# Theta and phi in plain fp32, two tiles at a time in half the columns of TensorE, and the output made in the loaded x

### What is the reference?

```python
# layer 0, per image
f = einsum('bni,bim->bnm', theta0(x), phi0(x)) / n
wy = w @ einsum('bnm,bmi->bni', f, g0(x)) + w_b
x1 = batchnorm(wy) * gamma + beta + x
# layer 1, per image; theta and phi have 32 channels, g has 128
theta = conv1x1(x1, theta_w, theta_b)            # 4096 queries
phi = maxpool2(conv1x1(x1, phi_w, phi_b))        # 1024 keys
attention = softmax(theta^T phi)
g = maxpool2(conv1x1(x1, g_w, g_b))              # 1024 values
out = gamma * (out_w @ (g @ attention^T) + out_b) + x1
```

### What was edited?

Theta and phi are made for two tiles at once: tile 2p in columns 0 to 63 of TensorE and tile 2p + 1 in columns 64 to 127, of one bank, with plain fp32 matmuls from unsplit x and an unsplit copy of y (`own_y_plain`, a second copy by ScalarE): 12 fp32 matmuls of 64 columns in the place of 12 split products (36 matmuls). The splits of the projection weights go. The first products all stand behind the variance product; the last image's stages have parts of y between them instead. Pooling, bias and low part of phi are taken of both tiles at once. The pooling of the far keys moves behind the low part of phi of pair 1, ahead of theta's low parts of tiles 2 and 3. The low part of y is made from the plain copy. x of the core's own tiles has a place of its own, is loaded once, and the output is made in it and stored from it: the second load and the waits on stores go. The biases stand in both halves of the partitions. The diff, cut to its core:

```diff
 
-PROJECTED = "ttttgggggggg"
+PROJECTED = "ttgggggggg"
 PROJECTIONS = [("tp" if kind == "t" else "g", PROJECTED[:i].count(kind)) for i, kind in enumerate(PROJECTED)]
 WEIGHT_X_STEP = ("g", 0)
 BANKS_P = 4
+PAIRS = NT // 2
 
...
-        sww_s = sb("sww", [P, KT, DV])
-        w1_parts = sb("w1_parts", [P, KT, 4 * D], F32R)
-        wy_parts = sb("wy_parts", [P, 4 * D], F32R)
-        wxh, wxl = sb("wxh", [P, C], F32R), sb("wxl", [P, C], F32R)
+        wy_s = sb("wy", [P, 2 * D])
+        x_own = sb("x_own", [P, NT, KT, CH])
+        y_plain = sb("y_plain", [P, NT, CH])
         junk = sb("junk", [P, KT, DV + U_W])
-        sw1_s, w32 = sb("sw1", [P, KT, W1]), sb("w32", [P, KT, W1])
...
 
         def bank(kind, p):
-            return B_TP + PROJECTIONS.index((kind, p)) % BANKS_P
-
-        def tp_bank(p):
-            return bank("tp", p)
+            return B_TP + (PROJECTIONS.index((kind, p)) + PAIRS) % BANKS_P
+
+        def tp_bank(pair):
+            return bank("tp", pair)
+
+        def theta_rows(p):
+
+            return slice(2 * D * (p % 2), 2 * D * (p % 2) + D)
+
+        def phi_rows(p):
+            return slice(2 * D * (p % 2) + D, 2 * D * (p % 2 + 1))
+
+        def hi_rows(p):
+
+            return slice(2 * D * (p % 2), 2 * D * (p % 2) + D)
+
+        def hi_copy_rows(p):
+            return slice(2 * D * (1 - p % 2), 2 * D * (1 - p % 2) + D)
+
+        def near(p):
+            return slice(p * PCH, (p + 1) * PCH)
...
 
-            for m in range(NT):
-
-                if m == 3:
-                    sp.wait_ge(keys_hi, 1)
-                    for rows, part in FAR:
-                        sp.dma_start(phi4[D:2 * D, part].bitcast(F32), key_h[rows].bitcast(F32)).then_inc(keys_second, 16)
+            def copy_theta(m):
+
                 sp.wait_ge(th_hi, m + 1)
-                sp.dma_start(theta4[2 * D:3 * D, m].bitcast(F32), theta4[0:D, m].bitcast(F32)).then_inc(th4[m], 16)
-
-            def load_xadd(t):
-
-                sp.dma_start(xadd[:, t % 2], x_v[:, :, t * CH:(t + 1) * CH]).then_inc(xadd_in[t % 2], 16)
-
-            load_xadd(0)
-            load_xadd(1)
+                sp.dma_start(theta4[hi_copy_rows(m), m].bitcast(F32), theta4[hi_rows(m), m].bitcast(F32)).then_inc(th4[m], 16)
+
+            copy_theta(0)
+            copy_theta(1)
+            sp.wait_ge(keys_hi, 1)
+            for rows, part in FAR:
+                sp.dma_start(phi4[D:2 * D, part].bitcast(F32), key_h[rows].bitcast(F32)).then_inc(keys_second, 16)
+            copy_theta(2)
+            copy_theta(3)
+
             for t in range(NT - 1):
                 for m in range(KT):
                     sp.wait_ge(y_ev, KT * t + m + 1)
-                    sp.dma_start(out_v[:, m, t * CH:(t + 1) * CH], ostage[:, m]).then_inc(stored[m], 16)
-                if t + 2 < NT:
-
-                    load_xadd(t + 2)
+                    sp.dma_start(out_v[:, m, t * CH:(t + 1) * CH], x_own[:, t, m]).then_inc(stored[m], 16)
             for h in range(2):
                 for m in range(KT):
                     sp.wait_ge(y_ev, KT * (NT - 1) + KT * h + m + 1)
-                    sp.dma_start(out_v[:, m, (NT - 1) * CH:][:, column_half(h)], ostage[:, m, column_half(h)]).then_inc(stored[m], 16)
+                    sp.dma_start(out_v[:, m, (NT - 1) * CH:][:, column_half(h)], x_own[:, NT - 1, m, column_half(h)]).then_inc(stored[m], 16)
...
-            def keys_out(p):
-
-                part = slice(p * PCH, (p + 1) * PCH)
-                pool.wait_ge(phi_hi, p + 1)
-                nc.gpsimd.tensor_scalar(phi4[0:D, part], phib[D:2 * D, p % 2], 1.0, 1.0, ALU.mult, ALU.mult).then_inc(phi_two, 1)
-                pool.wait_ge(phi_two, p + 1)
-                nc.gpsimd.tensor_tensor(phi4[2 * D:3 * D, part], phib[D:2 * D, p % 2], phi4[D:2 * D, part], ALU.subtract).then_inc(phi_lo, 1)
-                pool.wait_ge(phi_lo, p + 1)
+            def near_keys_out(pair):
+
+                pool.wait_ge(phi_hi, pair + 1)
+                for p in (2 * pair, 2 * pair + 1):
+                    nc.gpsimd.tensor_scalar(phi4[0:D, near(p)], phih[phi_rows(p), pair].bitcast(F32), 1.0, 1.0,
+                                            ALU.mult, ALU.mult).then_inc(phi_moved, 1)
+                    pool.wait_ge(phi_moved, 4 * pair + p % 2 + 1)
+                pool.wait_ge(phi_lo, pair + 1)
+                for p in (2 * pair, 2 * pair + 1):
+                    nc.gpsimd.tensor_scalar(phi4[2 * D:3 * D, near(p)], phil[phi_rows(p), pair], 1.0, 1.0,
+                                            ALU.mult, ALU.mult).then_inc(phi_moved, 1)
+                    pool.wait_ge(phi_moved, 4 * pair + 2 + p % 2 + 1)
 
             def far_keys_out():
 
-                pool.wait_ge(keys_biased, 1)
+                pool.wait_ge(keys_hi, 1)
                 for j, (rows, part) in enumerate(FAR):
-                    nc.gpsimd.tensor_scalar(phi4[0:D, part], key_b[rows], 1.0, 1.0, ALU.mult, ALU.mult).then_inc(keys_moved, 1)
+                    nc.gpsimd.tensor_scalar(phi4[0:D, part], key_h[rows].bitcast(F32), 1.0, 1.0, ALU.mult, ALU.mult).then_inc(keys_moved, 1)
                     pool.wait_ge(keys_moved, j + 1)
-                pool.wait_ge(keys_hi, 1)
-                nc.gpsimd.tensor_tensor(key_l[:], key_b[:], key_h[:], ALU.subtract).then_inc(keys_lo, 1)
...
-            for p in range(2):
-                keys_out(p)
+            for pair in range(PAIRS):
+                near_keys_out(pair)
             far_keys_out()
-            for p in range(2, NT):
-                keys_out(p)
...
+            def own_y_plain(t):
+                act.wait_ge(vx_mm, t + 1)
+                nc.scalar.copy(y_plain[:, t], own_bank(t)).then_inc(vx_plain, 1)
+
...
             own_y_hi(0)
             gram_out(B - 1)
+            own_y_plain(0)
             own_y_hi(1)
+            own_y_plain(1)
             image_out(B - 1, SYM)
+            image_out(B - 1, TEE)
+            image_out(B - 1, KAY)
             own_y_hi(2)
-            image_out(B - 1, TEE)
-            own_y_hi(3)
-            image_out(B - 1, KAY)
             image_out(B - 1, ZEE)
+            own_y_plain(2)
 
             act.wait_ge(variance, 1)
             nc.scalar.activation(smc(S_RT, KT), smc(S_VAR, KT), ACT.Sqrt, bias=smc(S_EPS), scale=1.0 / B).then_inc(root, 1)
             nc.scalar.add_instruction(mybir.InstLoadActFuncSet(name=nc.get_next_instruction_name(), act_func_set_id=EXP_LN_SET))
+            own_y_plain(3)
+            own_y_hi(3)
 
             act.wait_ge(wy_mm, 1)
-            nc.scalar.copy(wy_parts[:, 0:2 * D], psum[:, 1, 448:448 + 2 * D]).then_inc(wy_hi, 1)
+            nc.scalar.copy(wy_s[:], psum[:, 1, 448:448 + 2 * D]).then_inc(wy_out, 1)
 
             def weight_g_hi():
                 act.wait_ge(w_sum, 2)
                 nc.scalar.copy(wk(W_GH, DV), w32[:, :, 0:DV]).then_inc(w_hi, 1)
 
-            def far_keys_biased():
+            def far_keys_high():
 
                 act.wait_ge(keys_pool, 1)
                 act.wait_ge(key_bias_set, 1)
-                nc.scalar.activation(key_b[:], keyp[:], ACT.Identity, bias=key_bias[:]).then_inc(keys_biased, 1)
                 nc.scalar.activation(key_h[:], keyp[:], ACT.Identity, bias=key_bias[:]).then_inc(keys_hi, 1)
 
...
             def theta_hi(p):
 
-                act.wait_ge(th_mm, p + 1)
+                act.wait_ge(phi_pool, p // 2 + 1)
                 if p == 0:
                     act.wait_ge(bias_ev, 1)
-                nc.scalar.activation(theta4[0:D, p], psum[0:D, tp_bank(p)], ACT.Identity, bias=smc(S_BT, 1, D)).then_inc(th_hi, 1)
-
-            def phi_hi_out(p):
-
-                act.wait_ge(phi_pool, p + 1)
-                if p >= 2:
-
-                    act.wait_ge(phi_lo, p - 1)
-                for place in (phib[D:2 * D, p % 2], phi4[D:2 * D, p * PCH:(p + 1) * PCH]):
-                    ins = nc.scalar.activation(place, phip[D:2 * D, p % 2], ACT.Identity, bias=sm[D:2 * D, S_BT:S_BT + 1])
-                ins.then_inc(phi_hi, 1)
+                rows = theta_rows(p)
+                nc.scalar.activation(theta4[hi_rows(p), p], psum[rows, tp_bank(p // 2)], ACT.Identity,
+                                     bias=sm[rows, S_BT:S_BT + 1]).then_inc(th_hi, 1)
+
+            def phi_hi_out(pair):
+
+                act.wait_ge(phi_pool, pair + 1)
+                nc.scalar.activation(phih[:, pair], phip[:, pair], ACT.Identity, bias=smc(S_BT)).then_inc(phi_hi, 1)
+                for p in (2 * pair, 2 * pair + 1):
+                    rows = phi_rows(p)
+                    nc.scalar.activation(phi4[D:2 * D, near(p)], phip[rows, pair], ACT.Identity,
+                                         bias=sm[rows, S_BT:S_BT + 1]).then_inc(phi_two, 1)
 
             def bias_g(p):
                 act.wait_ge(g_raw, p + 1)
@@ -612,18 +630,17 @@
             for i, (kind, p) in enumerate(PROJECTIONS):
                 for e in blocks_at(i - 1):
                     exponent1(e)
-                if kind == "tp":
```

(210 more changed lines are left out.)

### Where does the old version spend its time?

One profiled execution on the slowest core, in us unless ns is written; L12 is line 12 of the kernel. 1 busy time (PEld: TensorE's weight loads), 2 busy tenths in 40 slices (PEclk: granted clock), 3 DMA queues, 4 the chain that ended last, 5 costly groups with the idle time before them and its releaser, 6 DMA issues.

```text
span 183.8 us, 2962 instructions; the slowest of 8 cores (182.2 to 183.8 us)
## 1 busy us (share of the span) xinstructions
PE 169.2 (92%) x1104; PEld 145.7 (79%) x1104; DVE 132.2 (72%) x224; ACT 105.6 (57%) x187; POOL 33.6 (18%) x64
## 2 busy tenths in 40 slices
PE   6489969999999989999999998996989999899991
PEld 2489959999999979999886756784668787688991
DVE  0467349557875699779645598998897999757463
ACT  3465353455916693295336286688998976545210
POOL 2000003000000000000001147000365633653400
PEclk9999999999999999999999999999999999999998
DMA  5999999999999998100392011600000001523413
GB/s 126 256 314 292 333 326 329 348 304 280 327 297 324 311 320 293 74 4 0 82 298 80 0 29 36 210 25 2 5 0 2 0 0 61 150 78 82 146 62 114
DMA packets 12799, 29.04 MB, mean 158 GB/s; under 512 B 1392, under 2 KB 3184, under 8 KB 12784
## 3 DMA queue, kind: packets, MB, share of 16 engines
q1 hardware_dynamic: 12784, 28.85, 50.2%
HBM read 26.42 MB, written 2.10 MB: 155 GB/s over the span
## 4 chain that ended last, share of the span: by engine, by line
PE 57%; DVE 19%; DMA 13%; issue 3%; POOL 2%; ACT 2%; SPq 0%; DVEq 0%; POOLq 0%; ACTq 0%
DMA in_ring<-in_xT 12%; PE psum L674 7%; DVE nmax L1258 7%; PE psum L654 6%; PE psum L656 6%; PE psum L655 6%; PE psum L675 5%; PE psum L676 5%; DVE pT L1275 3%; PE psum L677 3%; PE psum L919 3%; PE psum L706 2%; PE psum L711 2%; DVE xT L1119 2%; PE psum L887 2%
## 5 line engine op out<-in xcount | busy, mean ns | idle before, releaser
L674 PE MATMUL psum<-xT 128*128 128x258 f32 x128 | 43.6, 340 | 5.8 <-DVE xT L1119 3.5
L1119 DVE TENSOR_TENSOR xT<-in_ring,xT 128x1024 fp32r<-128x1024 f32 x29 | 35.1, 1221 | 15.3 <-ACT xT L491 15.1
L491 ACT CAST xT<-in_ring 128x1024 fp32r<-128x1024 f32 x29 | 30.2, 1053 | 11.5 <-DMA in_ring<-in_xT 11.5
L675 PE MATMUL psum<-xT 128*128 128x258 f32 x128 | 36.3, 284 | 0.0
L676 PE MATMUL psum<-xT 128*128 128x258 f32 x128 | 36.2, 283 | 0.0
L674 PEld LDWEIGHTS psum<-xT 128*128 128x128 f32 x128 | 24.3, 190 | 8.2 <-DVE xT L1119 4.2
L434 POOL TENSOR_SCALAR pT<-expT 128x1024 fp32r<-128x1024 f32 x16 | 22.4, 1397 | 37.1 <-ACT expT L593 37.1
L677 PE MATMUL psum<-xT 128*128 128x130 f32 x128 | 28.8, 225 | 0.0
L1275 DVE TENSOR_TENSOR pT<-expT,pT 128x1024 fp32r<-128x1024 f32 x16 | 20.9, 1304 | 5.8 <-POOL pT L434 5.8
L675 PEld LDWEIGHTS psum<-xT 128*128 128x128 f32 x128 | 24.5, 191 | 0.1
L676 PEld LDWEIGHTS psum<-xT 128*128 128x128 f32 x128 | 24.2, 189 | 0.0
(11 more groups left out here) (197 smaller groups left out, 314.9 us busy)
## 6 DMA issues: line engine op xcount, KB each, us to landing
in_ring<-in_xT SPq DMA_DIRECT2D x29, 512.0 KB, 12.8
xl<-in_x SPq DMA_DIRECT2D x8, 512.0 KB, 13.0
x_plain<-in_x SPq DMA_DIRECT2D x4, 512.0 KB, 8.5
xadd<-in_x SPq DMA_DIRECT2D x4, 512.0 KB, 5.3
in_ring<-in_xT SPq DMA_DIRECT2D x6, 256.0 KB, 6.2
out_y<-ostage SPq DMA_DIRECT2D x6, 256.0 KB, 2.9
out_y<-ostage SPq DMA_DIRECT2D x4, 128.0 KB, 1.9
wgtT<-in_wgtT SPq DMA_DIRECT2D x1, 256.0 KB, 13.2
```

Source lines behind the costliest of these rows:

```text
L491: nc.scalar.copy(xT_hi(n), xt_in[:, n % XRING]).then_inc(tr_hi, 1)
L674: nc.tensor.matmul(gram_bank(b, GRAM_C)[:, 0:SYMW], own[:, 0:P], own[:, 0:SYMW], start=first, stop=last)
L675: nc.tensor.matmul(gram_bank(b, GRAM_A)[:, 0:SYMW], low[:, 0:P], own[:, 0:SYMW], start=first, stop=False)
L1119: tt(xT_lo(n), xt_in[:, n % XRING], xT_hi(n), ALU.subtract).then_inc(tr_lo, 1)
```

### How fast was the old version?

| | |
|---|---|
| time, median of 3 runs | 185.21 us (184.86 to 188.13) |
| profiled execution | 185.63 us, span of its slowest core 183.8 us |
| spans of the cores | 182.2 to 183.8 us |
| busy, of the span | TensorE 92%, VectorE 72%, ScalarE 57%, GpSimd 18% |
| chain that ended last | TensorE 57%, VectorE 19%, DMA 13%, issue 3% |
| granted clock of TensorE | 1.0 until 130 us, 0.99 after |

### What was expected?

It took the wait chain between 95 and 116 us, through TensorE, far-key pooling, ScalarE and GpSimd's copies, as the bound. 1.3 - 0.6 - 0.5 = +0.2 us gave 185.4 us, range 183.3 to 187.2.

### Faster or slower?

New time over old: 1.0158, so slower.

The kernel with the change takes 187.91 us in the median (187.03 to 188.48), against 185.14 us before: a ratio of 1.0158, with a 95% interval of 1.0134 to 1.0182. By that ratio it is 2.9 us slower (2.8 us between the medians), outside the range that was given. One of the ten executions before took 203.2 us, in a slower state that the chip takes now and then; the ratio is of the others. The profiled execution took 187.33 us, and its slowest core has a span of 185.4 us.

The account below looks back on a forecast made before the run.

Parts of the forecast that it names:

- a delay of 1.3 us: Before the first row maximum: theta low of tiles 2 and 3 ahead of the pooling of g starts it about 1.3 us later.
- less 0.6 us: At the output: making it in x takes away waits on stores and reloads, 0.6 us in the trace.
- less 0.5 us: From 120 to 130 us: further gain of TensorE offsets about 0.5 us of the delay.
- the two gains: Offsets to the delay: 0.6 us from the output made in x and about 0.5 us from TensorE's further gain.
- The way to the other side: At the far keys: pooling, copies and phi's waits shrink from four to two, energies start 2 us earlier, time 183.0 us.
- TensorE's work shrinks from 8.3 to 5.7 us: In theta and phi's products: six fp32 groups replace the split products, removing 2.6 us if 64-column tiles run side by side.
- Most of that was filler: Between the last image's stages: 2.1 us of the removed work becomes waits; far keys' products end near 109.7, not 108.5 us.
- The far keys' pooling begins 2 us later: On VectorE and ScalarE: pooling starts near 110.5 us instead of 108.50, copies finish near 115.3 us against 115.06.

### Why was the prediction wrong?

The prediction said 185.4 us, no change to speak of; it is 187.91 us. The slowdown has two causes, of which the prediction had the first. The new order of VectorE and ScalarE makes the first energies (the first products of queries and keys) start 1.37 us later after the last Gram product, 28.88 us for 27.51, on all cores. And TensorE, which has less work and waits longer, gets two pauses there, 0.95 and 0.72 us with a transpose of 0.3 us between them, where it had one of 0.9 us. Behind them some cores run at half clock for 3 to 4 us and lose 1.6 us. The time is that of the slowest of eight cores, and it pays most of this. With the pauses filled by six useless matmuls the kernel took 186.57 us for 187.91, with the first energies where they were. With ScalarE making the high part of theta of tile 2 ahead of that of the far keys (the keys from the other half of the image), which removes 0.84 us of the delay and keeps the clock up at once, it took 185.67 us, level with the kernel before (ratio 1.0019, 0.9986 to 1.0052).

By ratios to the kernel before, which was measured beside each (185.14 us beside the change, 185.46 us beside the experiments), the account is: 1.58% in all; 0.88% (1.6 us) gone when the pauses are filled; 0.50% (0.9 us) more when ScalarE's two instructions are swapped as well; 0.20% (0.4 us) left, with an interval of -0.16 to 0.55% that holds both zero and the 0.7 us by which the first energies are still later in that kernel. The medians by themselves give 1.3, 0.7 and 0.7 us.

The prediction's sum was a delay of 1.3 us, less 0.6 us, less 0.5 us, +0.2 us. Measured, its terms are a delay of 1.4 us, nothing, nothing, and 1.3 to 1.6 us for the clock, which the sum did not have: 2.7 to 3.0 us for the 2.8 to 2.9 us by which the kernel is slower. The steps that failed are the two gains and the missing clock. The way to the other side that it named, first energies 2 us earlier, did not come either. That the time stayed within 2% of before, to which the prediction gave by far its largest chance, is no merit of that sum.

Step by step:

- *TensorE's work shrinks from 8.3 to 5.7 us, if two 64-column tiles run side by side.* Right: 3.58 us for the four groups of first products and 0.94 us for each of the two groups of second products, 5.5 us. A group of two 64-column fp32 products of 512 columns costs 0.90 us, 4.2 cycles of 2.4 GHz a column. Two readings on the way were loose: the 0.23 us is one of the three matmuls of a split product, which the sum of 36 matmuls used rightly, and the 0.95 us from which the prediction took its 4.2 cycles are 4.5 at 2.4 GHz. The Trainium skill (FP8 and Floating Point Precision, TensorE Precision Notes) says that true fp32 takes four passes through the array; this trace agrees, at 4.2 cycles a column with two tiles abreast.
- *Most of that was filler between the last image's stages, where waits take its place, and the far keys' products end 1.2 us later.* Right, and nearly in size: they end 22.24 us after the last Gram product, where it was 20.68 us, 1.6 us later. The products of g start 22.48 us after it, where it was 22.18 us: nothing of TensorE's 2.8 us arrives there. TensorE waits 0.93 us in the last image's first stage, as VectorE's low part of y now waits for the new plain copy of y ahead of the Gram sums, 0.30 us ahead of the variance product and 0.50 us ahead of the far keys' products.
- *The far keys' pooling begins 2 us later, their copies are done near 115.3 us, theta's low parts stand ahead of the pooling of g, and the first row maximum starts 1.3 us later.* Right in mechanism and nearly in size: set beside the core shown before, with 1.84 us added to core 1's times, the pooling is at 110.6 us, the last copy of the far keys lands at 115.3 us and the first row maximum is at 117.5 us, 1.5 us later. But the copies are not what the first energies wait for, as the step had it. They wait for the low part of the output weights, which VectorE makes behind the pooling of g and ends at 116.4 us; so the delay of VectorE falls on TensorE itself, and makes its second pause. Ahead of the far keys' pooling VectorE now idles for 0.75 us before theta's low part of tile 0, since ScalarE waits for VectorE's pooling, which takes all 128 partitions of the bank, where it ran beside it before; taking that wait away was not tried. Behind that pooling VectorE idles for 1.18 us, for the high part of theta of tile 2, which ScalarE makes behind the far keys. Of core 1 after the change:

```profile
104.81 0.74 DVE L1250 SCALAR_TENSOR_TENSOR theta<-psum,sm,theta 32x512 fp32r<-32x512 f32 x1 [0.75 <-ACT theta L561]
115.65 1.22 DVE L1287 TENSOR_REDUCE nmax<-psum 128x1 f32<-128x1024 f32 x1
```

- *The output made in x gives back 0.6 us.* Wrong. The wait of TensorE for the output is 0.6 us after as before. It is a wait for VectorE's 0.74 us instruction, which in the kernel before waited for no store and no load, and the stretch from the second pass to the end went from 55.34 to 55.43 us. The step took a wait whose releaser is the output tile for a wait on that tile's memory.
- *TensorE's saving gives back another 0.5 us.* Wrong. Past the first energies nothing got shorter: 13.35 us to the second pass before, and 13.39 us on the cores at full clock. A gain on an engine that does not hold the chain was booked, though the same text had said that VectorE could not win the time back.
- *The clock.* Missing from the sum. The profile before already showed TensorE pausing 0.9 us at this place, with all cores at full clock; the prediction took work off TensorE ahead of the pause and made the chain that ends it longer, but it did not ask what the clock does then. The Trainium skill (TensorE: Matmul & The Clock Gate, "What's actually happening") describes a gate that sets the array's clock to half or full by how busy TensorE has been. The trace agrees on two cores of eight, with 0.50 granted behind 3 us in which TensorE was busy for 1.33 us; the six others kept 1.00 behind the same pauses, and no run here shows why.

### What carries over to other kernels?

Work taken off an engine that doesn't hold the chain turns into pauses of that engine, and pauses of TensorE in front of a dense stretch can cost time of their own (here 1.3 us of the median, given back by filling them): ask of each cut what TensorE does with the time. When a producer and its consumers are regrouped, look at the order within each engine for an instruction that another engine waits for and that could stand one place earlier; here one swap was worth 2.2 us, 0.7 us of it by the chain and the rest by the clock. In a program whose time is that of the slowest of eight cores, something that hits only some of the cores is nearly a cost of the whole: 1.6 us on each core that was hit were 1.3 us of the median.

### What did the runs show of the hardware that was not expected?

- Two pauses of TensorE of 0.95 and 0.72 us, with one transpose between them, were followed by a granted clock of 0.50 for 3 to 4 us on cores 1 and 4, while the six other cores kept 1.00 behind the same pauses. With one pause of 0.9 us (the kernel before) or of 1.05 us (theta of tile 2 moved ahead of the far keys on ScalarE) no core of eight fell in that stretch of the profiled execution. Over all executions a mean granted clock below 0.99 was found on 44 of 88 cores with the two pauses, and on 27 of 200, 10 of 80 and 7 of 80 cores in the kernel before, with theta moved, and with the pauses filled.
- Six matmuls added to the pause made the kernel 1.3 us faster and delayed nothing that mattered: the first energies stayed at 28.89 us from the last Gram product, against 28.88.
